# A hybrid layer on one core: the third half projection of a state-space step ahead of its first outputs, four buffers of weighed decays, and C's second half in another bank

## The edit

Within a step the first half of gate (in a group's last step of C) is multiplied ahead of the first half of the outputs instead of behind it. Four buffers g_t take the place of two, one for each half and head. GpSimd weighs all four before it sums squares and gates the last pair's second half; the gate's second silu on ScalarE stands behind the square, and VectorE makes both differences before skip. C's second half is projected into the output bank b_o instead of b_first, and its taps and silu move from the group's last step to the tail. In the tail the decays of the next pair are spread over more output tiles, and the norm's factors are signalled in two halves. In attention the moves of queries count on two semaphores, those for q_b issued first, and the scores for the maximum wait for q_b's alone. The masks `halves` are made in the setup, and VectorE makes spread_w in GpSimd's place. Some prologue semaphores are joined into one counter. Where the diff only renames the arguments of a helper (pair and group in the place of one running number) it is left out below.

```diff
...
@@ -155,6 +156,13 @@
...
                                             ).then_inc(ident_ready, 1)
+                nc.gpsimd.memset(m.halves[:, :], 1.0).then_inc(m.halves_set, 1)
+                pool.wait_ge(m.halves_set, 1)
+                nc.gpsimd.affine_select(out=m.halves[:, :], in_=m.halves[:, :], compare_op=ALU.is_ge, fill=0.0,
+                                        base=0, pattern=[[1, P]], channel_multiplier=-64).then_inc(m.halves_set, 1)
+                pool.wait_ge(m.halves_set, 2)
+                nc.gpsimd.affine_select(out=m.halves[:, :], in_=m.halves[:, :], compare_op=ALU.is_ge, fill=0.0,
+                                        base=63, pattern=[[-1, P]], channel_multiplier=64).then_inc(m.halves_set, 1)
             @block.tensor
             def _(pe):
@@ -617,8 +625,8 @@
...
              "vals", "vslot", "ot_out", "neg_cleared"))
-        moved, row_landed, kb_landed, km_landed = (
-            [sem(f"at_{n}{k}") for k in range(2)] for n in ("moved", "neg_row", "key_b", "key_m"))
+        qa_moved, qb_moved, row_landed, kb_landed, km_landed = (
+            [sem(f"at_{n}{k}") for k in range(2)] for n in ("qa_moved", "qb_moved", "neg_row", "key_b", "key_m"))
         qc_landed = [sem(f"at_q_content{k}") for k in range(4)]
...
@@ -665,11 +673,12 @@
                 def move_queries(pr, k):
...
                     after(sp, st_ready, pr * 8 - 24)
+                    heads = [slice(64 * e, 64 * e + 64) for e in range(2)]
                     for e in range(2):
-                        rows = slice(64 * e, 64 * e + 64)
-                        sp.dma_start(q_b[k % 4][0:64, e, :], q_p[k % 2][0][rows, :]).then_inc(moved[k % 2], 16)
-                        sp.dma_start(q_a[k % 4][0:64, e, :], q_p[k % 2][0][rows, :]).then_inc(moved[k % 2], 16)
-                        sp.dma_start(q_a[k % 4][64:128, e, :], q_p[k % 2][1][rows, :]).then_inc(moved[k % 2], 16)
+                        sp.dma_start(q_b[k % 4][0:64, e, :], q_p[k % 2][0][heads[e], :]).then_inc(qb_moved[k % 2], 16)
+                    for e in range(2):
+                        sp.dma_start(q_a[k % 4][0:64, e, :], q_p[k % 2][0][heads[e], :]).then_inc(qa_moved[k % 2], 16)
+                        sp.dma_start(q_a[k % 4][64:128, e, :], q_p[k % 2][1][heads[e], :]).then_inc(qa_moved[k % 2], 16)
                 def move_max(pr, k):
...
@@ -829,7 +838,7 @@
                 def scores_for_max(pr, k, n):
...
                     if n == 0:
-                        pe.wait_ge(moved[k % 2], (pr - k % 2) * 48 + 96)
+                        pe.wait_ge(qb_moved[k % 2], (pr - k % 2) * 16 + 32)
                         pe.wait_ge(qc_landed[k % 4], (pr - k % 4) * 8 + 32)
...
@@ -847,6 +856,7 @@
                 def scores(pr, k, u):
...
                     if u == 0:
+                        pe.wait_ge(qa_moved[k % 2], (pr - k % 2) * 32 + 64)
                         pe.wait_ge(row_landed[k % 2], (pr - k % 2) * 8 + 16)
...
@@ -1074,15 +1085,6 @@
             @block.gpsimd
             def _(pool):
-                nc.gpsimd.tensor_copy(spread_w[:, :, :], m.ident[:, :].unsqueeze(2).to_broadcast([P, P, 4])
-                                      ).then_inc(halves_set, 1)
-                nc.gpsimd.memset(m.halves[:, :], 1.0).then_inc(halves_set, 1)
-                pool.wait_ge(halves_set, 2)
-                nc.gpsimd.affine_select(out=m.halves[:, :], in_=m.halves[:, :], compare_op=ALU.is_ge, fill=0.0,
-                                        base=0, pattern=[[1, P]], channel_multiplier=-64).then_inc(halves_set, 1)
-                pool.wait_ge(halves_set, 3)
-                nc.gpsimd.affine_select(out=m.halves[:, :], in_=m.halves[:, :], compare_op=ALU.is_ge, fill=0.0,
-                                        base=63, pattern=[[-1, P]], channel_multiplier=64).then_inc(halves_set, 1)
                 for t in range(TT):
...
@@ -1397,10 +1399,20 @@
...
-    def freed(u, z, h):
-
-
-        return (bank_free[(0, 1, 2, 0)[2 * z + h]], (u * 2 + 1, u + 1, u + 1, u * 2 + 2)[2 * z + h] + CREDIT)
+    def of_bc(r):
+        return isinstance(r, int) and r == 0
+
+    def proj_bank(r, z, h):
+        return (b_first, b_second, b_third, b_o if of_bc(r) else b_first)[2 * z + h]
+
+    def freed(g, r, z, h):
+
+
+        half = 2 * z + h
+        if half == 3 and of_bc(r):
+            return (bank_free[3], g + 1 + CREDIT)
+        count = (g * 17 + (1 if of_bc(r) else r * 2), g * 9 + (r + 1), g * 9 + (r + 1), g * 17 + (r * 2 + 1))[half]
+        return (bank_free[(0, 1, 2, 0)[half]], count + CREDIT)
     def is_last(g, j):
...
@@ -1534,7 +1546,7 @@
...
                                                 xdt[k][:, 4 * h + t, 64 * e:64 * e + 64],
-                                                g_t[e][:, t * P:(t + 1) * P], start=True, stop=True)
+                                                g_t[2 * h + e][:, t * P:(t + 1) * P], start=True, stop=True)
                 last.then_inc(y_ready, 2)
             def cb_products(g, h):
...
@@ -1566,48 +1578,47 @@
...
                     for h in range(2):
-                        multiply(weights, z, 0, h)
+                        multiply(weights, z, 0, 0, h)
                 weights = pair_weights(0, 0)
                 for h in range(2):
-                    multiply(weights, 0, 1, h)
-                multiply(weights, 1, 1, 0)
+                    multiply(weights, 0, 0, 1, h)
+                multiply(weights, 1, 0, 1, 0)
                 for q in range(4):
...
                 cb_products(0, 1)
-                multiply(weights, 1, 1, 1)
+                multiply(weights, 1, 0, 1, 1)
                 cb_products(0, 2)
             def step(g, j, k, first, left):
-                n, u = g * GP + j, g * 9 + j + 2
+                n, to = g * GP + j, (g + 1, 0) if is_last(g, j) else (g, j + 2)
                 turn_hs(g, j, k, 0, first)
...
                     w = bc_weights(g + 1) if is_last(g, j) else pair_weights(n + 1, 1 - k)
-                    multiply(w, 0, u, 0)
-                    multiply(w, 0, u, 1)
+                    multiply(w, 0, *to, 0)
+                    multiply(w, 0, *to, 1)
+                    multiply(w, 1, *to, 0)
                 if first:
...
                 outputs(n, k, 0)
-                if left:
-                    multiply(w, 1, u, 0)
                 if first:
...
                 if left:
-                    multiply(w, 1, u, 1)
+                    multiply(w, 1, *to, 1)
             def tail(g, more):
-                u, n = g * 9 + 10, g * GP + GP - 1
+                n = g * GP + GP - 1
                 outputs(n, 1, 1)
...
                     w = pair_weights(n + 1, 0)
-                    multiply(w, 0, u, 0)
-                    multiply(w, 0, u, 1)
-                    multiply(w, 1, u, 0)
+                    multiply(w, 0, g + 1, 1, 0)
+                    multiply(w, 0, g + 1, 1, 1)
+                    multiply(w, 1, g + 1, 1, 0)
                     cb_products(g + 1, 0)
...
@@ -1618,14 +1629,15 @@
...
                 if more:
-                    multiply(w, 1, u, 1)
+                    multiply(w, 1, g + 1, 1, 1)
...
                                             rms[:, t:t + 1].to_broadcast([P, P]), m.ident[:, :], start=True, stop=True)
-                last.then_inc(rstd_ready, 1)
+                    if t % 4 == 3:
+                        last.then_inc(rstd_ready, 1)
                 if more:
...
@@ -1770,40 +1789,41 @@
...
             def step(g, j, k, first, left):
-                n, u = g * GP + j, g * 9 + j + 2
+                n = g * GP + j
                 bc = is_last(g, j)
+                to = (g + 1, 0) if bc else (g, j + 2)
                 cv, t0 = g * 10 + j + 3, (g + 1 + PAIRS if bc else n + 1)
...
                     return
-                first_tap(u, 0, cv, t0, 0)
-                first_tap(u, 0, cv, t0, 1)
+                first_tap(*to, 0, cv, t0, 0)
+                first_tap(*to, 0, cv, t0, 1)
                 if bc:
...
                         bc_silu(g + 1, 0, h)
-                    first_tap(u, 1, cv + 1, t0 + GROUPS, 0)
-                    first_tap(u, 1, cv + 1, t0 + GROUPS, 1)
+                    first_tap(*to, 1, cv + 1, t0 + GROUPS, 0)
+                    first_tap(*to, 1, cv + 1, t0 + GROUPS, 1)
                     square(g, j - 1, 1)
                     bc_silu(g + 1, 1, 0)
-                    bc_silu(g + 1, 1, 1)
                 else:
...
                         silu_pair(g, j + 1, 1 - k, h)
-                    for h in range(2):
-                        silu_gate(g, j + 1, 1 - k, h)
+                    silu_gate(g, j + 1, 1 - k, 0)
                     if not first:
                         square(g, j - 1, 1)
+                    silu_gate(g, j + 1, 1 - k, 1)
                     decays(n + 1, 1 - k)
             def tail(g, more):
...
                 if more:
-                    for h in range(2):
-                        first_tap(g * 9 + 10, 0, g * 10 + 12, (g + 1) * GP, h)
```

(117 more changed lines are left out.)

44 lines of the change are left out of this document (24 added, 20 removed).

## The program it belongs to

```python
proj = x @ in_proj_w.T                      # 512 -> gate 8192 | hs 8192 | B 8*128 | C 8*128 | dt 128
hBC = silu(depthwise_conv4(hBC))            # causal, 4 taps, over hs, B and C
dt = clip(softplus(dt + dt_bias), 0, 100)
A_cum = cumsum(dt * A) in chunks of 128     # 128 heads of 64, 8 groups of B and C
Y_diag = C·B * exp(segsum(A_dt)) @ (hs*dt)  # within a chunk of 128 tokens
Y_off  = C @ (state of the chunk before) * exp(A_cum)
g = (Y_diag + Y_off + hs*D) * silu(gate)
out = g * rsqrt(mean of g*g over a group of 1024) * norm_w
return out @ out_proj_w.T
```

## The kernel as it stood

| | |
|---|---|
| time, median of 3 runs | 2684.2 us (2679.03 to 2690.38) |
| profiled execution, its own time | 2682.07 us |
| its span | 2680.5 us |
| granted TensorE clock, mean | 0.97 of full |
| busy: TensorE, VectorE, ScalarE, GpSimd | 90%, 61%, 53%, 46% |
| half projections L1504 from w_pair, hi part of x | 2048 matmuls, 654.1 us busy, 387 ns each as modelled, 42.7 us idle before |
| weighing, GpSimd L2077 | 256, 1269 ns each, 295.1 us idle before |
| sum of squares, GpSimd L2095 | 128, 1275 ns each |
| gating, GpSimd L2087 | 128, 1317 ns each |
| xdec, GpSimd L2066; square, ScalarE L1713; gate's silu, ScalarE L1698 (one of each in the timeline) | 1.04 us; 0.61 us; 0.60 us |
| two clippings, ScalarE L1705 (timeline) | 1.99 us |
| a table load, ScalarE (timeline) | 1.28 us |

### Its profile

The page is one execution under the profiler, slowest core; times in us unless marked ns, Lnnn a source line. Parts: engine busy times, 40 slices in busy tenths (PEclk is TensorE's granted clock), DMA queues, the critical chain, the costliest instruction groups (busy, mean ns, idle before and its releaser), DMA issues.

```text
span 2680.5 us, 49745 instructions
## 1 busy us (share of the span) xinstructions
PE 2423.5 (90%) x14783; PEld 1224.1 (46%) x14783; DVE 1648.1 (61%) x2277; ACT 1423.2 (53%) x2074; POOL 1244.6 (46%) x1259
## 2 busy tenths in 40 slices
PE   5799999999999978798998998998998998989969
PEld 3244444444444424354555454454554554544544
DVE  4355655555566646566576576666665675765746
ACT  3355555555555541476376366375474563663742
POOL 2255455555555551066165274273362571661651
PEclk8799999999999988999999999999999999999989
DMA  4688888888888871154054153252251351450620
GB/s 107 196 218 236 234 237 233 238 242 232 235 232 234 239 213 46 50 136 126 20 138 108 32 136 90 61 132 73 67 144 47 88 136 35 117 125 20 134 60 32
DMA packets 398198, 367.31 MB, mean 137 GB/s; under 512 B 248930, under 2 KB 284338, under 8 KB 398146
## 3 DMA queue, kind: packets, MB, share of 16 engines
q1 hardware_dynamic: 365474, 252.87, 38.1%
q0 software_dynamic: 32672, 113.79, 13.2%
HBM read 178.86 MB, written 81.79 MB: 97 GB/s over the span
## 4 chain that ended last, share of the span: by engine, by line
PE 33%; issue 8%; POOL 6%; ACT 6%; DVE 4%; ACTq 1%; POOLq 1%; DVEq 0%
PE bank L1504 16%; PE bank L1642 10%; POOL g_t L2077 3%; ACT acum_slot L1708 2%; PE bank L1535 2%; POOL gated L2087 2%; DVE conv L1858 2%; PE bank L1524 2%; ACT y L1713 1%; ACT gated_h L1819 1%; ACT acum_slot L1705 1%; DVE gated L2047 1%; PE bank L1670 1%; DVE gated_l L2055 1%; PE bank L1626 1%
## 5 line engine op out<-in xcount | busy, mean ns | idle before, releaser
L1504 PE MATMUL bank<-xT_hi,w_pair 128*128 128x512 f16 x2048 | 654.1, 387 | 42.7 <-DVE conv L1858 42.7
L937 ACT ACTIVATE probs<-bank 128x512 f32<-128x512 f32 x512 | 304.9, 597 | 373.5 <-PE bank L856 368.6
L1858 DVE SCALAR_TENSOR_TENSOR conv<-bank,chan,conv 128x510 f32<-128x510 f32 (+2 forms) x480 | 352.1, 745 | 227.9 <-ACT conv L1682 201.1
L2077 POOL TENSOR_TENSOR g_t<-acum_slot,cb_diag 128x512 f32<-128x512 f32 x256 | 319.5, 1269 | 295.1 <-ACT acum_slot L1708 273.6
L1504 PE MATMUL bank<-xT_lo,w_pair 128*128 128x512 f16 x1024 | 395.9, 387 | 0.0
L989 DVE TENSOR_REDUCE neg_max<-bank 128x2 f32<-128x512 f32 x512 | 324.2, 685 | 115.9 <-PE bank L837 115.3
L1504 PEld LDWEIGHTS bank<-xT_hi,w_pair 128*128 128x128 f16 x2048 | 204.2, 100 | 292.7 <-issue 46.8
L1642 PE MATMUL bank<-wout,gated_h 128*128 128x512 f16 x1024 | 305.8, 380 | 18.4 <-DVE gated_l L2055 18.4
L2095 POOL TENSOR_TENSOR sq_sum<-sq_sum,y 128x512 f32<-128x512 f32 x128 | 163.2, 1275 | 196.1 <-ACT y L1713 195.9
L975 DVE SCALAR_TENSOR_TENSOR q_l<-bank,q_h 128x512 f16<-128x512 f32 x128 | 87.8, 686 | 196.6 <-ACT q_h L910 196.6
L837 PE MATMUL bank<-key_m,q_b 89*128 89x256 f16 x1024 | 169.7, 277 | 43.0 <-DMA q_a<-q_l 19.0
(11 more groups left out here) (214 smaller groups left out, 4218.8 us busy)
## 6 DMA issues: line engine op xcount, KB each, us to landing
acum_slot<-acum_rows SPq DMA_DIRECT2D x128, 512.0 KB, 4.1
pair_raw<-_L_attn_b_in_proj_w_dram POOLq DMA_DIRECT2D x64, 512.0 KB, 5.8
pair_cut<-w_pair POOLq DMA_DIRECT2D x64, 512.0 KB, 3.6
rope_raw<-in_L_attn_a_Wq_rope_dram SPq DMA_DIRECT2D x64, 256.0 KB, 5.4
out_raw<-L_attn_b_out_proj_w_dram POOLq DMA_DIRECT2D x64, 256.0 KB, 6.5
q_b<-q_h SPq DMA_DIRECT2D x128, 128.0 KB, 2.4
q_a<-q_h SPq DMA_DIRECT2D x128, 128.0 KB, 2.4
q_a<-q_l SPq DMA_DIRECT2D x128, 128.0 KB, 2.5
```

The source lines that it names most:

```text
L937: nc.scalar.activation(probs[u][:, :, :].rearrange("p e q -> p (e q)"), st_bank[u % 2][:, :], ACT.Exp, scale=EXP_SCALE).then_inc(exp_done, 1)
L1504: last = nc.tensor.matmul(b_proj[z][h][:, :], x, w_, start=i == 0, stop=i == len(passes) - 1)
L1858: nc.vector.scalar_tensor_tensor(acc[:, :, back:], src[:, :, 0:256 - back], chan[:, ds(t0, 1), 3 - back], acc[:, :, back:], ALU.mult, ALU. ...
L2077: nc.gpsimd.tensor_tensor(g_t[e][:, :], acum_k[k][:, e, h * HALF:(h + 1) * HALF], cb_diag[:, 4 * h:4 * h + 4, :].rearrange("p t l -> p (t ...
```

## Measured

The edit saved 2.3% of the run time.

The changed kernel takes 2622.45 us (median of 4 runs, 2620.33 to 2623.67); the kernel before, on the same chip, 2683.28 us. The ratio is 0.977 with a 95% interval of 0.9747 to 0.9792: 61 us faster. The profiled execution took 2623.67 us, with a span of 2622.1 us and a mean granted clock of 0.973 (0.970 before).

What follows compares the result with a forecast made beforehand. TensorE was taken to set the pace in the state-space stage. C's bank -28, steps -33, attention -10 and masks -5 summed to -76 us, giving 2610 us, range 2570 to 2655.

Steps and rivals of the forecast that it cites:

- C's bank: Group ends and prologue: another bank for C's second half saves two thirds of TensorE's 42.7 us wait, -28 us.
- the steps at 14.8 us: State-space stage: steps shorten from 15.39 to about 14.8 us, -33 us over 56 steps.
- a ring of GpSimd and ScalarE: State-space steps: weighings, exponential, xdec, sum of squares, gating, square, silu and clippings take 14.0 to 14.6 us with hand-overs.
- slower end: State-space steps: ring lasts 16.6 us through a table load and slow hand-overs; +67 less 43 elsewhere, 2708 us; slower chance 0.03.
- The attention's term: Attention: of the scores' 19.0 us wait for the queries' low part, -10 us is taken.
- The masks: Between the stages: masks made in the setup free up to 9.8 us, of which -5 us is taken.

## Afterwards

### Why the time came out as it did

**The time was near the forecast in part by luck.** 2610 us was forecast and 2622.45 measured, inside the range, because errors cancelled in part: the steps gave 10 us where 33 were forecast, the attention 19 where 10 were, the rest together about 29 where 33 were (28 for C's bank at the group ends and in the prologue, 5 between the stages).

**The main cause of the 61 us.** Two waits went, and little took them back. C's second half no longer holds the bank that the next pair's projection needs: with it alone put back into the first bank the kernel takes 2660.26 us, 38 us more, and TensorE waits 36.4 us for its taps again. And the scores for the maximum no longer wait for the low part of the queries, which they don't read: with the moves alone put back the kernel takes 2644.04 us, 21.6 us more, with an 18.9 us wait. The two are not shares that add up to the 61 us, since the steps gave 10 us as well: with C's half back in the first bank the seven tails take 586.0 us, 5 more than in the kernel before, so something else of the change costs time there. Which part, no run here separates.

**The step of the prediction that failed: the steps at 14.8 us.** The argument was that a half projection of 2.6 us ahead of the outputs covers TensorE's 0.94 us wait for the weighed decays, and that GpSimd's new order makes a ring of GpSimd and ScalarE just under the step, so part of the gain would stay. The first half is right: moving that projection alone, in the old kernel, gave steps of 14.48 us in the place of 15.39 and 2635.18 us in the place of about 2681. The ring is there too, and without its collision a round took no more than 14.51 us, where 14.0 to 14.6 were estimated. What was missed is the collision. The change also moves VectorE's second difference (a subtraction on the decays' cumulative sums) ahead of skip (which adds hs*D to the outputs), where it runs beside the gating on GpSimd, an instruction of the ring. The gating began 0.30 us after the difference and took 2.26 us in the place of 1.26; the ring grew to 15.50 us, longer than the old step of 15.39. In the first two steps of a group, before the ring's first round is through, 14.48 us still show.

**The ring's length was right by luck.** The operations that the forecast names add up to 12.8 us by the table of the kernel before; 1.2 to 1.8 us were left for hand-overs. A table load of 1.28 us, which the forecast kept for its slower end, stands in the ring (at 1546.01 us, between the clippings and the exponential), as it stood in the old kernel's steps (1231.83 us); the allowance covered it. The slower end, 16.6 us, was not reached: the ring came to 15.50 us, and through the collision and not through the load.

**How that is known.** With the difference alone put back to the end of VectorE's step the gating takes 1.30 us, the steps 14.48 us, and the kernel 2569.25 us. With GpSimd's order alone put back, so that two weighings (2.5 us) and the collision leave the ring, the steps are 14.48 us as well, and the kernel takes 2556.37 us. Left undone, either of the two moves would have about doubled the gain over the kernel before, from 61 to 114 or 127 us. With the square behind both silus of the gate again, the kernel takes 2625.58 us, no different: the ring holds the same instructions in another order.

**What the collision is.** In this trace the difference has two inputs in the on-chip memory, acum_slot and steps, and ends at 1541.20 us; the gating that began inside it ends 1.14 us later, about its own full duration. The Trainium skill's page "SBUF — State Buffer", section "Who interferes with whom", says that a VectorE instruction with two inputs in SBUF contends with a GpSimd instruction that reads SBUF, and that the port pair which the two share is an exclusive lock. The trace agrees: 1.0 us was added, and where the difference was moved, the instruction that it then ran into (a sum of squares) took 1.67 us instead of 1.27. It is the same for every kind of GpSimd instruction that began inside a difference between 1300 and 1500 us, in six of the kernels: a gating, a sum of squares or a weighing (1.26 to 1.28 us by itself) ended 1.12 to 1.15 us after the difference, an xdec (1.04 us by itself) 0.89 to 0.91 us. The taps are a control: they read one input from a bank, and two weighings beside them (from 1536.38 us) take 2.51 us together, their usual time. And the kernel before had the collision already, once in a group's first step: a gating that began at 1342.17 us, inside a difference of 1341.83 to 1343.05, took 2.00 us. That the port is the reason is the page's statement; the runs show the times.

**The attention's term was sized at half.** Of the 19.0 us that TensorE waited for the queries' low part, 10 were counted. The wait for VectorE's maxima stayed (15.8 us and 16.0); the idle time ahead of the scores themselves grew from 6.6 to 12.1 us and that ahead of the projection of the queries fell from 14.0 to 11.0; the stage's last score came 19.3 us earlier. One execution gives that no closer than a few us: the last score starts at 967.8 to 974.7 us in the five kernels with the new moves and at 987.0 to 990.8 us in the three with the old.

**C's bank was sized about right.** Two thirds of TensorE's 42.7 us wait were forecast, 28 us. At the group ends a new wait appeared, 3.5 us ahead of the last outputs for y (the outputs with skip added), since VectorE now does the taps of C's first half before skip; yet the seven tails shrank by 25.7 us in all, 2.1 to 5.0 us each, and the way from the attention's last score to the first output product, which holds the rest of that wait, by 3.9.

**The masks gave 1 us, not 5.** Half of TensorE's wait for them was forecast. Their 9.8 us wait at the border of the stages is gone, but TensorE stands at the same place for 8.8 us with its own sequencer named as the cause; from the attention's last score to that instruction it is 10.9 us where it was 11.9. The trace before had shown it: GpSimd itself stood idle 8.72 us at that border and began its work for the masks only at 1001.09 us, so that making them held TensorE for no more than the last 1.6 us. What the sequencer does there no run here shows.

### What to carry to other kernels

When a wait is covered, look for the ring that will set the pace next: start at an instruction, follow what releases what through all engines until it comes round to the same instruction of the next step, and add up the durations. A wait's named releaser is only the last link; when an edit that halves such a wait leaves the time alone, the ring is elsewhere. Before an instruction on VectorE or GpSimd is moved, look in the timeline at what the other of the two runs at that time, and keep instructions of the ring from starting inside a VectorE operation on two on-chip inputs. On a stage's border, ask of a wait's releaser when it could begin itself: a wait for it can hide one that stays.

### What the runs showed that was not expected

A GpSimd multiplication of 128 by 512 float32 took 2.26 us when it began inside a VectorE subtraction of 1.42 us, and 1.26 us without it: 1.0 us for an overlap at its start. (The subtraction, 1.21 us by itself, was held up too: it had begun inside a sum of squares on GpSimd.) Moving that overlap out of the ring was worth 53 us of 2622. And the kernel's step has a floor of 14.47 to 14.48 us that the changed kernel's first steps of a group and three differently ordered kernels met to 0.01 us; in these three the profile has TensorE busy in all of the 86.86 us of six such steps.

The group ends gain when the steps do, and the clock has a part in it. With GpSimd's order put back, six of the seven tails take 76.2 us, where the changed kernel's take 78.7 to 80.2. Of that, 1.1 us is TensorE's wait for y, 2.4 us in the place of 3.5. The rest is its busy time, 72.95 us in the place of 74.3 to 75.8 for the same matmuls: these six tails ran at a granted clock of 1.00, 2.4 GHz throughout, while the changed kernel's ran at 0.96 to 0.98, with the clock at 1.2 GHz for a while from about the end of that wait on (16 output products right behind it took 1.95 us in the place of 1.09). In the seventh tail the clock fell behind the shorter wait as well, and it took 77.9 us; what decides whether it falls no run here shows.
